# A mixture-of-experts stage: gathered expert slots in place of all experts on all tokens

## The chip, the cores and the metric

The kernel runs on one core of a Trainium2 chip. The metric is device microseconds of one execution, the median of several runs. Five engines work beside each other and meet at semaphores: TensorE (PE in the profile, its weight loads PEld), VectorE (DVE), ScalarE (ACT), GpSimd (POOL) and SyncE (SP), which issues most DMAs. POOL issues some DMAs too. PSUM, where TensorE writes, has eight banks: three "work" banks, three for attention scores and two for "values".

## The reference, cut to what matters

Four layers follow each other on x of 4 x 512 tokens of width 128: an attention with a compressed key/value, a pre-norm block (attention with 16 heads of 8, then a mixture of experts), a second plain attention with 16 heads of 8, and a gated feed-forward layer. After each, a residual is added. The experts:

```python
h2 = layernorm(x, ln2_g, ln2_b)
flat = h2.reshape(-1, d)                       # 2048 x 128
capacity = int(math.ceil(CAPF * N / E))        # 2.0 * 2048 / 8 = 512
gates = softmax(flat @ Wgate)
_, top_inds = top_k(gates, 2)
pos = cumsum(mask, axis=0) * mask - 1          # place of the token in its expert
keep = (pos < capacity) & mask
exp_in[e_flat, p_eff] = flat[t_flat]           # 8 experts x 512 slots
hmid = gelu(exp_in @ W1 + b1)                  # 128 -> 512
exp_out = hmid @ W2 + b2                       # 512 -> 128
moe[t_flat] += exp_out[e_flat, p_g] * gate
```

Each token has two experts out of eight. An expert takes its first 512 tokens; later ones are dropped. There are 4096 slots, two for each token.

## The kernel before, in words

A batch is 512 tokens, four tiles of 128. X holds the residual stream in SBUF, U the input of the pre-norm block. Each engine has its own program, written out by hand. The phases are A (first attention), B (second), M (experts), C (third) and F (feed-forward); A0, A1, A2 are the first batch's preparation, the loop over batches 0 to 2, and the last batch.

An attention batch is a loop of 43 steps (`STEPS`). In step n TensorE makes a tile of scores (`scores`, lines 796 to 816), a tile of products for row maxima that lies 15 tiles ahead (`max_scores`, 776), and the probabilities times the values of an earlier tile (`small_values_of`, 840). DVE takes the row maxima (1532), splits each group's maxima into three bf16 pieces (1552) and copies them, turned, into the operand rows (`turned`, 1566); TensorE's scores of a group wait for that copy (797 to 800). ACT makes exponentials (1285), POOL clears what is later than the query (1290 and 710). Beside it runs the preparation of the next batch. In the last batch of B there is none, and the first batch of the expert stage is prepared there (`first_routing`, lines 1172, 1411 and 1886): normalisation, logits, softmax, first and second choice, count, and the rounding of W1 into a high and a low part (1418, 1422, 1900). `less_peaks`, `first_choice`, `second_choice` and `kept_gates` (1808 to 1850) are chains of small DVE operations, each waiting for the one before.

The expert stage goes through four batches, and for each through eight experts (`experts`, lines 1115, 1403 and 1867). For one expert TensorE makes four hidden tiles of 128 x 512 tokens in three matmuls each (lines 1122 to 1124: high W1 by high input, low by high, high by low), ACT applies gelu (1407), TensorE multiplies by W2 (1110), and DVE adds the result, times the gate, to the accumulator (1861). A token's gate is 0 for experts that it did not choose. One expert's output product comes after the next expert's hidden tiles, so that gelu has time. Beside an expert's products run the next batch's normalisation and routing, and beside the last batch's experts C0, the preparation of the third attention: normalisation of batch 0, the q and k products, their split into three bf16 pieces (`plain`, 1931), the spill of the pieces to DRAM (`spill`, 597, from 661) and their loads as stacks QS and KS (608, 615). TensorE's first maxima of the third attention (`first_maxima`, 869, called at 1213) wait for all stacks. Each queue runs in the written order: SP's spills and loads, POOL's roots (`inverse_root`, 697).

## Time and profile before

| | us |
|---|---|
| median of 3 runs (1337.23 to 1338.48) | 1337.76 |
| the profiled execution | 1341.68 |
| its span, first to last instruction | 1339.2 |
| PE busy | 1207.6 |
| DVE busy | 896.8 |
| ACT busy | 656.6 |
| POOL busy | 364.7 |

The mean granted TensorE clock is 0.953. In the profile a row gives a start, a duration, the engine, the line of the kernel, the operation, and "out<-in"; in brackets stands the idle time before it and what ended that. Matmuls are pipelined, so the starts of two groups tell more than their durations.

### The profile page before, as it was taken

What the parts mean: (1) busy time and instruction counts of PE and PEld (TensorE: products, weight loads), DVE (VectorE), ACT (ScalarE), POOL (GpSimd) and SP (SyncE); (2) the same over time, 40 slices, a digit from 0 to 9 for tenths busy, and PEclk for the clock granted to TensorE, in tenths of its full rate; (3) what the DMA queues carried; (4) which work ended last, traced back from release to release, by engine and by line L of the source; (5) the groups of instructions that cost most, each with busy time, mean ns of one, the idle gap of its engine ahead of it and who ended that gap; (6) DMA issues with size and microseconds to landing.
All of it is one profiled execution on the core that took longest, in us unless ns stands there. A gap on an engine that the chain in (4) does not pass through costs nothing.

```text
span 1339.2 us, 24372 instructions
## 1 busy us (share of the span) xinstructions
PE 1207.6 (90%) x7568; PEld 806.6 (60%) x7600; DVE 896.8 (67%) x2381; ACT 656.6 (49%) x1132; POOL 364.7 (27%) x525
## 2 busy tenths in 40 slices
PE   6899989999998897788888889999999898989987
PEld 3477777777777675534343436888988444444434
DVE  3779878887886899587867672334333787876833
ACT  3367746755774564234343465545443244444542
POOL 2055434425542553122222221000000122222310
PEclk9799999999999897898989988999999699999999
DMA  5000000000000005421212100000003030313001
GB/s 129 1 1 2 1 1 0 0 0 1 0 0 16 1 21 116 125 76 28 67 35 67 36 1 1 1 0 0 0 1 85 19 85 19 84 39 98 1 1 31
DMA packets 51990, 39.87 MB, mean 30 GB/s; under 512 B 13092, under 2 KB 49488, under 8 KB 51920
## 3 DMA queue, kind: packets, MB, share of 16 engines
q1 hardware_dynamic: 51136, 38.66, 11.0%
q0 software_dynamic: 784, 0.38, 0.2%
q8 instruction: 31, 0.51, 0.2%
q14 instruction: 39, 0.32, 0.1%
HBM read 28.98 MB, written 9.44 MB: 29 GB/s over the span
## 4 chain that ended last, share of the span: by engine, by line
PE 68%; DVE 17%; issue 10%; ACT 2%; SPq 1%; DMA 1%; POOL 1%; DVEq 1%; POOLq 0%; ACTq 0%
PE values L849 9%; PE values L1110 9%; PE scores L811 8%; PE work L773 7%; PE values L835 7%; PE work L782 6%; PE scores L807 5%; DVE MX L1548 3%; PE work L1122 2%; PE work L1123 2%; PE work L1124 2%; PE scores L814 2%; PE work L951 2%; DVE sums L1595 1%; PE work L784 1%
## 5 line engine op out<-in xcount | busy, mean ns | idle before, releaser
L1290 ACT ACTIVATE PS<-scores 128x512 f32<-128x512 f32 x320 | 185.5, 599 | 224.2 <-PE scores L807 223.4
L705 POOL TENSOR_TENSOR PL<-full,PH 128x512 fp32r<-128x512 f32 x160 | 206.3, 1292 | 282.5 <-ACT PH L1266 282.4
L716 POOL TENSOR_SCALAR_AFFINE_SELECT PS<-PS 128x256 f32<-128x256 f32 (+1 forms) x320 | 119.7, 378 | 431.3 <-ACT PS L1290 430.7
L1548 DVE TENSOR_REDUCE MX<-work 128x1 f32<-128x512 f32 (+2 forms) x384 | 179.5, 506 | 60.2 <-PE work L784 57.0
L849 PE MATMUL values<-PS,VS 128*32 128x512 f32 (+3 forms) x1024 | 182.7, 463 | 1.5 <-POOL PS L716 1.2
L782 PE MATMUL work<-KS,QS 72*128 72x512 bf16 (+3 forms) x512 | 145.7, 326 | 23.2 <-DVE MX L1548 13.1
L1265 ACT ACTIVATE full<-scores 128x512 f32<-128x512 f32 x160 | 95.5, 597 | 134.7 <-PE scores L814 77.3
L1540 DVE CUSTOM_DVE_ANT_0 work<-work,causal 128x128 f32<-128x128 f32 (+3 forms) x256 | 120.5, 508 | 36.8 <-PE work L782 35.7
L807 PE MATMUL scores<-QS,KS 108*128 108x512 bf16 (+3 forms) x512 | 129.1, 317 | 6.3 <-ACT VS L1271 4.5
L1861 DVE SCALAR_TENSOR_TENSOR latent<-values,ge,latent 128x128 f32<-128x128 f32 x128 | 36.1, 344 | 132.6 <-PE values L1110 132.6
L1595 DVE RECIPROCAL sums<-sums 128x128 f32<-128x128 f32 x128 | 120.9, 945 | 0.0
L807 PEld LDWEIGHTS scores<-QS,KS 108*128 108x128 bf16 x512 | 39.0, 100 | 110.1 <-issue 58.7
L784 PE MATMUL work<-causal,identb 128*128 128x128 bf16 x512 | 103.6, 233 | 0.0
L811 PE MATMUL scores<-QH,latH 128*128 128x128 f32 (+3 forms) x256 | 95.6, 374 | 7.0 <-issue 5.7
L835 PE MATMUL values<-PH,VH 128*128 128x128 f32 (+3 forms) x256 | 93.0, 424 | 2.0 <-ACT yT L1282 2.0
L1266 ACT ACTIVATE PH<-scores 128x512 fp32r<-128x512 f32 x160 | 94.6, 591 | 0.0
L782 PEld LDWEIGHTS work<-KS,QS 72*128 72x128 bf16 x512 | 52.6, 103 | 59.0 <-DVE MX L1548 21.5
L849 PEld LDWEIGHTS values<-PS,VS 128*32 128x32 f32 x1024 | 44.7, 111 | 66.5 <-issue 43.8
L811 PE MATMUL scores<-QL,latH 128*128 128x128 f32 (+3 forms) x256 | 83.8, 327 | 0.0
L811 PE MATMUL scores<-QH,latL 128*128 128x128 f32 (+3 forms) x256 | 83.4, 326 | 0.0
L1407 ACT ACTIVATE full<-work,b1s 128x512 f32<-128x512 f32 x64 | 43.8, 689 | 76.4 <-PE work L1124 76.3
L835 PE MATMUL values<-PL,VH 128*128 128x128 f32 (+3 forms) x256 | 67.1, 323 | 0.0
(188 smaller groups left out, 2455.1 us busy)
## 6 DMA issues: line engine op xcount, KB each, us to landing
QS<-q_pieces SPq DMA_DIRECT2D x96, 96.0 KB
KS<-k_pieces SPq DMA_DIRECT2D x96, 96.0 KB
k_pieces<-piece SPq DMA_DIRECT2D x40, 128.0 KB, 2.4
q_pieces<-piece SPq DMA_DIRECT2D x24, 128.0 KB, 2.4
W<-in_w SPq DMA_DIRECT2D x1, 2048.0 KB
out<-X SPq DMA_DIRECT2D x4, 256.0 KB, 2.3
X<-in_x SPq DMA_DIRECT2D x1, 768.0 KB, 8.3
small<-in_w_small SPq DMA_DIRECT2D x1, 640.0 KB, 5.5
```

Source lines behind the costliest of these rows:

```text
L705: nc.gpsimd.tensor_tensor(PL[:, n % P_RING, :], full[:, n % FULL_RING, :], PH[:, n % P_RING, :].bitcast(F32), ALU.subtract).then_inc(s.low ...
L716: nc.gpsimd.affine_select(blocks, blocks, [[0, blocks.shape[1]], [1, P]], ALU.is_ge, nought, base=0, channel_multiplier=-1).then_inc(s.cau ...
L782: last = pe.matmul(bank[:, c:c + w], q(h, i * P, (i + 1) * P), k(h, 0, w), start=True, stop=added)
L807: last = pe.matmul(bank[:, c:c + w], passes[0][1](h, q0, q0 + P), passes[0][0](h, q0, q0 + w), start=True, stop=True)
L811: pe.matmul(bank[:, c:c + w], key(h, q0, q0 + P), q(h, q0, q0 + w), start=k == 0, stop=False)
L835: last = pe.matmul(pv[use % PV_BANKS][0:block.shape[1], T - w:T], block, part[:, n % P_RING, c:c + w], start=first, stop=final, skip_group ...
L849: last = pe.matmul(pv[g % PV_BANKS][row:row + COLS, T - w:T], VS[:, j, h, :], PS[:, slot, c:c + w], start=j == 0, stop=j == 2, skip_group_ ...
L1110: last = pe.matmul(pv[e % PV_BANKS][:, i * C:(i + 1) * C], hid2(e)[:, f, i * P:(i + 1) * P], W2[:, e * FT + f, :], start=f == 0, stop=f == ...
L1290: nc.scalar.activation(PS[:, n % PS_RING, :], st[n % ST_BANKS][:, :], ACT.Exp, scale=HD_S ** -0.5).then_inc(s.probs.sem, 1)
L1540: last = v.tensor_tensor_reduce(src[:, c:c + w], src[:, c:c + w], causal[:, T - w:T], 1.0, -3e38, ALU.add, ALU.max, MX[:, g % 2, i, h % GR ...
L1548: last = v.tensor_reduce(MX[:, g % 2, i, h % GROUP:h % GROUP + 1], src[:, c:c + w], AX_X, ALU.max, negate=True)
L1595: v.reciprocal(sums[:, p % 2, tokens], sums[:, p % 2, tokens]).then_inc(s.inverse.sem, 1)
```

## The change

Routing comes first for all tokens. Batches 0 to 2 (12 tiles, `ROUTED`) are routed together beside the last batch of B; batch 3 follows after that batch's output. From the count of a token within its expert come its two slots (`from_slot`), and from one-hot tables ("spots", 128 wide, and "ids") TensorE makes the list of each slot's token (`sources`). The normalised rows are written to DRAM (`rows_home`). POOL gathers 128 rows at a time with 32 indirect DMAs (`fetch`), TensorE transposes them, and each expert works on its 512 slots once. The results go to DRAM (`exp_out`), and POOL gathers them back with 32 indirect DMAs (`gather`), of which DVE adds two per token tile, times its weights, to X (`combine`). C0 comes after the experts. The diff, cut to its core:

```diff
-CONSTS, TABLES = 2, 6
-M_STEPS = 26
+CONSTS, TABLES = 3, 7
+FIRST_STEPS, LAST_STEPS = 50, 41
+ROUTED = (B - 1) * TILES
+SLOT_TILES = CAP // P
+CHOICES = 2
+ROUTE_NORM_STEPS = [3 * k for k in range(B - 1)]
+ROUTE_TURN_STEPS = [3 * k + 5 for k in range(B - 1)]
+LOGITS_STEP, PEAK_STEP, EXP_STEP, FIRST_CHOICE_STEP, SECOND_CHOICE_STEP, SUM_STEP, COUNT_STEP, SLOT_STEP = (
+    14, 15, 16, 18, 19, 21, 24, 25)
+SPOT_STEPS, FIRST_IDS_STEP, HOME_STEP = (26, 30, 40), 36, 38
-WEIGHT_STEP = 22
+WEIGHT_STEP = 24
...
 @block.sync
-            for dst, src in ((identf[:, :], ident_d), (order[:, :, :], order_d)):
+            for dst, src in ((identf[:, :], ident_d), (order[:, :, :], order_d), (spot[:, :], spot_d)):
...
+            sp.dma_start(b2s[:, :], b2.to_broadcast([P, EXPERTS * C])).then_inc(loaded_b2, 16)
+            for k in range(B - 1):
+                keep_rows(M0, k, k)
+            keep_rows(M1, 0, B - 1)
+            for e in range(EXPERTS):
+                sp.wait_ge(M1.evicted.sem, M1.evicted.at(0, e + 1))
+                sp.dma_start(exp_out[e * CAP:(e + 1) * CAP, :].rearrange("(i p) c -> p i c", p=P),
+                             OB[:, e % 2, :].rearrange("p (i c) -> p i c", c=C)).then_inc(rows_out[e % 2], 16)
...
 @block.gpsimd
+            def fetch(e, i):
+                nc.gpsimd.indirect_dma_start(
+                    XE[:, e, i, :], None, rows_home[:, :], bass.IndirectOffsetOnAxis(ap=sources[:, e, i:i + 1], axis=0)
+                ).then_inc(rows_in[e], 16)
+            inverse_root(M1, 0, 0)
+            pool.wait_ge(B2.pv.sem, B2.pv.at(0, PV_CALLS))
+            pool.wait_ge(rows_stored, 16 * B)
+            pool.wait_ge(M1.routed.sem, M1.routed.at(0, 1))
+            for e in range(EXPERTS):
+                for i in range(SLOT_TILES):
+                    fetch(e, i)
+            pool.wait_ge(M1.routed.sem, M1.routed.at(0, 2))
+            for k in range(2):
+                pool.wait_ge(rows_out[k], 16 * EXPERTS // 2)
+            for k in range(CHOICES * TILES):
+                gather(0, k)
             inverse_root(C0, 0, 0)
+            for b in range(1, B):
+                for k in range(CHOICES * TILES):
+                    gather(b, k)
...
 @block.tensor
+            def sources_of(s, of, k, batch):
+                pe.wait_ge(of.spots.sem, of.spots.at(0, k + 1))
+                for e in range(EXPERTS):
+                    for i in range(TILES):
+                        last = pe.matmul(to, spots[:, batch % 2, i, e, :], ids[:, t, e, :, :].rearrange("p a i -> p (a i)"),
+                                         start=i == 0, stop=i == TILES - 1)
+            def experts(s):
+                turn_slots(s, 0)
                 for e in range(EXPERTS):
+                    pe.wait_ge(s.inputs.sem, s.inputs.at(0, e + 1))
...
+                    if e + 1 < EXPERTS:
+                        turn_slots(s, e + 1)
                     if e >= 1:
+                        expert_out(s, e - 1)
+                expert_out(s, EXPERTS - 1)
...
+            for k in range(1, B - 1):
+                sources_of(M1, M0, k, k)
+            turn_rows(M1, 0, B - 1)
+            logits(M1, [B - 1])
+            count(M1, TILES)
+            sources_of(M1, M1, 0, B - 1)
+                experts(M1)
+                turn_h(C0, 0)
+                C0.work.wait_copied(pe, 0, "hT")
+                for name, w in third_products:
+                    product(C0, 0, name, w, hT[:, :])
                 stacked(C0, 0, range(GROUPS))
...
 @block.scalar
+            def take(s, e):
+                s.work.wait_ready(act, 0, f"x{e}")
+                nc.scalar.activation(EH[:, e % 2, :], src, ACT.Identity, bias=ln[:, 3:4], scale=ln[:, 2:3])
+                nc.scalar.activation(exact[e % 2], src, ACT.Identity, bias=ln[:, 3:4], scale=ln[:, 2:3])
...
 @block.vector
+            def spots_of(s, step, batch, first):
+                v.tensor_tensor(spots[:, batch % 2], expand(inside[:, first:first + TILES, :], P), table_row(iota[:, :], TILES),
+                                ALU.is_equal).then_inc(s.spots.sem, 1)
+            def evict(s, e):
+                dve.wait_ge(s.expert.sem, s.expert.at(0, e + 1))
+                bias = b2s[:, e * C:(e + 1) * C].rearrange("p (o c) -> p o c", o=1).to_broadcast([P, TILES, C])
+                v.tensor_tensor(OB[:, e % 2, :].rearrange("p (i c) -> p i c", c=C),
+                                pv[e % PV_BANKS][:, :].rearrange("p (i c) -> p i c", c=C), bias, ALU.add
+                                ).then_inc(s.evicted.sem, 1)
+            def combine(step, b):
+                dve.wait_ge(gathered[b], 16 * CHOICES * TILES)
+                for c in range(CHOICES):
+                    for i in range(TILES):
+                        last = v.scalar_tensor_tensor(X[:, t, :], G[:, b, c, i, :], weight[:, c, t:t + 1], X[:, t, :],
+                                                      ALU.mult, ALU.add)
...
+            spread_of(M1, 0, step, last_rows_of_U)
+            rows_normalised(M1, step, 0, B - 1)
+            for k in range(1, B - 1):
+                found_rows(M1, step, k)
+            less_peaks(M1, step, TILES)
+            first_choice(M1, step, TILES)
+            second_choice(step, TILES)
+            earlier_tiles(M1, step, TILES)
+            slots(M1, step, TILES, ROUTED)
+            spots_of(M1, step, B - 1, 0)
+            found_rows(M1, step, B - 1)
+            source_rows(M1)
+            homes(step, TILES, ROUTED).then_inc(M1.routed.sem, 1)
+            experts(M1)
...
+            combine(step, 0)
+            layernorm(C0, 0, c_step, 0, X[:, 0:TILES, :], H).then_inc(C0.normed.sem, 1)
+            combine(step, 1)
+            for w in range(2):
+                plain(C0, 0, c_step, w, 0)
+                plain(C0, 0, c_step, w, 1)
+            for b in range(2, B):
+                combine(step, b)
```

`rows_normalised` adds U to X and normalises U in place. `slots` turns the count into a slot and builds "ids" and "inside"; `homes` makes the slot numbers and weights.

## Rows read from the trace of the kernel before

**Rows 1.** Busy time by stage: PE, PEld, DVE, ACT, POOL, granted clock, DMA share, GB/s.

```profile
757.40:797.00 39.60, 33.72 (x234) 16.01 (x232) 31.58 (x97) 19.44 (x37) 10.23 (x27) 0.91 0.01 1
797.00:818.00 21.00, 16.49 (x90) 6.71 (x88) 6.25 (x12) 15.29 (x28) 6.79 (x15) 0.85 0.00 0
818.00:1042.40 224.40, 220.33 (x1506) 196.79 (x1506) 74.62 (x294) 102.74 (x146) 7.86 (x7) 0.99 0.06 16
1042.40:1062.00 19.60, 14.05 (x73) 7.71 (x74) 14.48 (x40) 3.11 (x5) 0.32 (x1) 0.62 0.00 0
```

**Rows 2.** Timeline at both ends of the expert stage: start, duration, instruction.

```profile
812.62 0.66 PE L858 MATMUL work<-identf,yT 128*128 128x128 f32 x4 [0.70 <-ACT yT L1299]
...
817.42 0.69 DVE L1905 TENSOR_TENSOR yT<-yT,work 128x512 f32<-128x512 f32 x1 [3.53 <-PE work L940]
...
818.17 0.79 PE L1122 MATMUL work<-hEH,W1H 128*128 128x512 f32 x1 [0.78 <-DVE yT L1905]
...
1042.46 0.38 PE L782 MATMUL work<-KS,QS 72*128 72x512 bf16 x1 [0.78 <-DMA KS<-k_pieces]
```

**Rows 3.** Timeline of DVE in the last batch's experts.

```profile
1031.89 1.13 DVE L1861 SCALAR_TENSOR_TENSOR latent<-values,ge,latent 128x128 f32<-128x128 f32 x4 [5.18 <-PE values L1110]
1038.22 1.13 DVE L1861 SCALAR_TENSOR_TENSOR latent<-values,ge,latent 128x128 f32<-128x128 f32 x4 [5.20 <-PE values L1110]
```

**Rows 4.** Timeline of DVE in one batch of experts: normalisation and routing.

```profile
934.18 0.85 DVE L1501 BATCH_NORM_STATS2 stats<-yT 128x6 f32 x4
...
935.77 0.17 DVE L1510 TENSOR_TENSOR veps<-mv,mean 128x4 f32<-128x4 f32 x1
937.06 1.12 DVE L1517 TENSOR_SCALAR H<-yT,mv,rstd 128x128 f32 x4 [1.12 <-POOL rstd L700]
...
963.38 0.19 DVE L1826 TENSOR_REDUCE lsum<-gates 128x4 f32<-128x32 f32 x1
...
967.85 0.17 DVE L1841 COPY before<-before 128x8 f32<-128x8 f32 x1
```

**Rows 5.** Groups by line: busy us, mean ns of one, idle before.

```profile
L1290 ACT ACTIVATE PS<-scores 128x512 f32<-128x512 f32 x320 | 185.5, 599 | 224.2 <-PE scores L807 223.4
...
L716 POOL TENSOR_SCALAR_AFFINE_SELECT PS<-PS 128x256 f32<-128x256 f32 (+1 forms) x320 | 119.7, 378 | 431.3 <-ACT PS L1290 430.7
...
L784 PEld LDWEIGHTS work<-causal,identb 128*128 128x128 bf16 x512 | 53.8, 105 | 15.1 <-issue 3.7
...
L700 POOL TENSOR_TENSOR rstd<-veps,neghalf 128x4 f32<-128x4 f32 x24 | 24.3, 1012 | 108.6 <-DVE veps L1510 108.6
...
L1728 DVE TENSOR_TENSOR piece<-rot,piece 128x512 bf16<-128x512 f32 x16 | 11.1, 692 | 0.6
...
L1086 PEld LDWEIGHTS work<-Wg,hT 128*128 128x128 f32 x32 | 4.1, 191 | 0.5 <-issue 0.3
```

**Rows 6.** Timeline of DVE and SP: C0's pieces, spills and stack loads.

```profile
1011.41 0.69 DVE L1937 COPY H<-work 128x512 f32<-128x512 f32 x1
...
1013.79 0.69 DVE L1728 TENSOR_TENSOR piece<-rot,piece 128x512 bf16<-128x512 f32 x1
...
1022.60 3.45 SPq L604 DMA_DIRECT2D k_pieces<-piece  x5
1027.87 1.13 SPq L612 DMA_DIRECT2D QS<-q_pieces  x3
```

**Rows 7.** Timeline of POOL at the start: its first and last of six loads.

```profile
1.88 0.77 POOL L695 DMA_DIRECT2D identb<-in_ident  x1 [0.32 <-POOL before L690]
...
4.74 0.58 POOL L695 DMA_DIRECT2D trib<-in_tri  x1
```

**Rows 8.** DMA issues: KB each, median us from issue to landing.

```profile
out<-X SPq DMA_DIRECT2D x4, 256.0 KB, 2.3
...
identb<-in_ident POOLq DMA_DIRECT2D x1, 32.0 KB, 2.8
...
trib<-in_tri POOLq DMA_DIRECT2D x1, 32.0 KB, 6.7
```

More of the change, by code:

```diff
@@ new lines, in program @@
+        own_row, own_tile, starts = spot[:, 0:1], spot[:, 1:1 + B * TILES], spot[:, 1 + B * TILES:]
+        iota = sb("iota", [P, P], BF16)
+        inside = sb("inside", [P, ROUTED, EXPERTS], BF16)
+        found = sb("found", [P, EXPERTS, 2, SLOT_TILES])
+        sources = sb("sources", [P, EXPERTS, SLOT_TILES], I32)
+        lmax = sb("lmax", [P, ROUTED])
+        lsum = sb("lsum", [P, ROUTED])
+        before = sb("before", [P, ROUTED + 1, EXPERTS])
+        maskb16 = sb("maskb16", [P, ROUTED, EXPERTS], BF16)
@@ new lines, in program, with table @@
+        before16 = sb("before16", [P, ROUTED, EXPERTS], BF16)
+        place = sb("place", [P, CHOICES, ROUTED])
+        weight = sb("weight", [P, CHOICES, B * TILES])
+        from_slot = sb("from_slot", [P, CHOICES, B * TILES], I32)
+        in_sums = iter(range(8))
+        def table(choices=1):
+            k = [next(in_sums) for _ in range(choices)][0]
+            flat = sums[:, :, :].rearrange("p a t -> p (a t)")
+            at = flat[:, k * ROUTED * EXPERTS:(k + choices) * ROUTED * EXPERTS]
+            if choices > 1:
+                return at.rearrange("p (a i e) -> p a i e", a=choices, e=EXPERTS)
+            return at.rearrange("p (i e) -> p i e", e=EXPERTS)
@@ L1099, in routed, with logits @@
-            def routed(s, b):
-                pe.wait_ge(s.inputs.sem, s.inputs.at(b, 1))
-            def expert_out(s, b, e):
+            def logits(s, batches):
+                for batch in batches:
+                    s.work.wait_copied(pe, 0, f"hT{batch}")
+                s.work.wait_free(pe, 0, "logits")
+                for k, batch in enumerate(batches):
+                    for i in range(TILES):
+                        t = k * TILES + i
+                        last = pe.matmul(work[s.work.bank("logits")][:, t * EXPERTS:(t + 1) * EXPERTS],
+                                         routed_hT[batch][:, i * P:(i + 1) * P], Wg[:, :], start=True, stop=True)
+                last.then_inc(s.work.ready.sem, 1)
@@ new lines, in source_rows, with homes @@
+            def source_rows(s):
+                v.scalar_tensor_tensor(sources[:, :, :], found[:, :, 1, :], float(P), found[:, :, 0, :], ALU.mult, ALU.add
+                                       ).then_inc(s.routed.sem, 1)
+            def homes(step, tiles, start):
+                both, each = chosen[:, :, 0:tiles, :], some[:, :, 0:tiles, :]
+                at, now = place[:, :, 0:tiles], slice(start, start + tiles)
+                step(v.tensor_tensor(each, both, twice(rank[:, 0:tiles, :]), ALU.mult))
+                step(v.tensor_reduce(at, each, AX_X, ALU.add))
+                v.tensor_copy(from_slot[:, :, now], at)
+                step(v.tensor_tensor(each, both, twice(lg[:, 0:tiles, :]), ALU.mult))
+                step(v.tensor_tensor(each, each, twice(gates[:, 0:tiles, :]), ALU.mult))
+                return v.tensor_reduce(weight[:, :, now], each, AX_X, ALU.add)
```

500 lines of the change are left out of this document (251 added, 249 removed).

## The prediction

> **What bounds the kernel now.** I read the busy table by stage first [rows 1]. From 818.0 to 1042.4 us, the expert stage, TensorE is busy 220.3 of 224.4 us at a granted clock of 0.99, DVE 74.6 and POOL 7.9: TensorE alone sets this stage, and it is dense. Before it, in the last batch of the second attention (757.4 to 818.0), DVE is nearly as busy as TensorE up to 797 (31.6 and 33.7 of 39.6) and nearly free afterwards (6.3 of 21.0). Then the timeline at the two ends of the stage [rows 2]: the last addition into U starts at 817.42, the first expert matmul at 818.17, and the first row maximum of the third attention at 1042.46. The piece that is rebuilt is 1042.46 - 817.42 = 225.0 us long, nothing in it is empty, and the third attention's normalisation, q/k products, pieces, spills and stack loads lie inside it beside the experts and cost almost nothing: the maxima wait 0.78 us for the last stack load.
>
> **What it removes.** 32 passes (4 batches x 8 experts) become 8 passes over 512 slots. One pass without routing beside it repeats every 6.33 us, from 1031.89 to 1038.22 [rows 3].
>
> **What it adds in front (t = 0 at the last addition into U).** Last batch alone, in DVE's order, with TensorE, ACT and POOL between:
> - the addition 0.7 [rows 2], statistics, POOL's root and the normalising 4.0, from 934.18 to 938.18 [rows 4]; the new addition into X fits into the 1.12 us wait for POOL: 4.7.
> - Beside that, TensorE multiplies spots by ids for two batches: 32 weight loads each at 0.105 (L784) [rows 5] and as many tiny matmuls, 3.3 a batch. The transposes queue behind both: 7.
> - transposes 0.7 (as at 812.62) [rows 2], ACT's copy 0.6 (L1290), 8 logit passes at 0.2 less overlap (L1086) [rows 5], 0.9, and semaphores: 9.5.
> - peaks, exponential, both choices and tile sums: 4.6 from lsum to the last copy, 963.38 to 968.02 [rows 4], plus 1.0 for peaks and the exponential: 15.2. The count and about eight small slot operations at 0.2 to 0.3: 18.
> - spots: one bf16 tensor_tensor of 4 x 8 x 128 = 4096 elements. The nearest row does 512 elements in 0.69 (L1728) [rows 5], so 0.16 fixed and 1.04 ns an element: 4.3. All its operands are bf16, where that row's are not, so half, 2.2, is the other end; one operand repeats along its innermost axis, so I take 4.3. Then 3.3 for the products and 0.5 for found and sources: 26.1.
> - four gathers at g each, 2.6 to landing, then transposes, two ACT copies, DVE's low part and semaphores, 2.9: first expert matmul at 31.6 + 4g.
>
> **The gathers.** The trace has no indirect transfer. g, POOL's time for one of 128 rows, is bounded below by a direct load of 128 rows, 0.58 [rows 7]. A gather must also read 128 indices. POOL's cheap passes take 0.38 and 1.01 (L716 and L700) [rows 5], so 0.96 to 1.59; I take the middle, g = 1.25. Landing: 2.3 to 2.8 for a transfer that finds the queue empty [rows 8], taken as 2.6. The upper end is one transfer at a time, 2.3 (out<-X) [rows 8]. Six POOL loads speak against that: issued from 1.88 to 5.32 us, the first lands at 4.7, the last at 4.74 + 6.7 = 11.4 [rows 7, 8], so five more land in 6.7 us, 1.35 each, and beside SP's loads.
> The Trainium skill (DMA: Bandwidth & Descriptors, "Anatomy of one DMA - SWDGE (gpsimd) path") fits one software transfer as 2.0 us fixed plus its bytes at 436 GB/s, an estimate of 2.15 us for 64 KB. Read as latency it agrees with the 2.8 us landing; read as a price for each in turn it would give 1326.
>
> **The eight passes.** 8 x 6.33 plus 7 transposes of 0.7, 55.5. TensorE, idle for some 35 us before, starts at the lower level as at 818.17 (0.79 for the first matmul against 0.4 later): 2. The second pass has no output product to hide its inputs, 2.2, and the last output waits for a gelu, 1: 61. The gathers keep up as long as 4g stays under a pass, to g near 1.8. Evictions (0.7 a pass) and stores hide under TensorE.
>
> **What it adds behind (T = last expert matmul).** Eviction 0.8; store, 0.6 to issue and 2.3 to land [rows 8]: 3.7. Eight gathers and landing: 6.3 + 8g. DVE adds eight 128x128 products at 0.28 [rows 3]: 8.7 + 8g. Normalisation 4.0: 12.7 + 8g. Now the order bites: DVE adds batch 1 before it touches q, and those gathers stand in POOL's queue behind the root of batch 0, so they land only at 14.2 + 16g and are added by 16.6 + 16g; the q and k products are ready long before. Pieces 2 x 3.07, from 1011.41 to 1014.48 [rows 6]: 22.8 + 16g. First k spill to first stack load 5.3, first stack load to first maximum 14.6 [rows 2, 6]: 42.7 + 16g, 62.7 at g = 1.25. All of this was hidden and now is bare. Batches 2 and 3 are added by 16.6 + 32g = 56.6, inside that. The first maxima are unchanged: 19.6 us with the clock at 0.62 already [rows 1].
>
> **The second attention's last batch.** Three batches are routed here instead of one. Up to row maximum 39, DVE gains two normalisations (2.9 each), three additions into X (0.75), eight tile sums (0.2), wider tables (1.1) and loses 2.1: some +9 on 31.6 busy of 39.6, of which waits absorb about 3: +6. After that come slots 4.0, two spots of 4.3 and eight low parts of W1, with the third turned maxima between them, which TensorE's scores need, and ACT waits for the low parts before it goes on with exponentials: DVE works 20 us where the schedule has 8; then 3 us of products on TensorE. Less what later idle time takes, I put the stage at +17, between +5 (half-price spots, stalls absorbed) and +25. Two more loads at the start (spot, iota): 0.6 [rows 7].
>
> **Sum.** 31.6 + 4g + 61 + 42.7 + 16g = 135.3 + 20g, 160.3 at g = 1.25, in place of 225.0: -64.7. Plus 17 and 0.6: -47.1. The profiled execution took 1341.7 with a span of 1339.2; the median of three is 1337.8. The difference is applied to the median: 1291.
>
> **Rivals.**
> - *Faster still (0.10).* spots at half price and gathers at the floor: 135.3 + 11.6 = 146.9, a further 2 off spots on the front, +9 in the attention: -70, 1267. For: DVE's copies of bf16 and the empty second half of the stage [rows 1]. Against: POOL must read indices.
> - *Transfers in turn (0.06).* A gather waits for the one before, g = 2.3. Above g = 1.8 POOL sets the end of the experts, 28.7 + 32g for the last landing and 13.1 of work, and above 1.6 the additions of batches 2 and 3 set the start of the maxima: 58.4 + 64g in all. At 2.3 it is 205.6, -1.8 with the 17.6: 1336, no change. Against it, the landings 1.35 apart.
> - *Slower (0.11).* POOL's software, not the transfer, sets g, index by index. 58.4 + 64g reaches 207.4, the break-even, at g = 2.33. The 64 issues stand at two places, before the experts and before the third attention, both bare. At g = 3, 250.4: 1381. For: there is no row, and four to five times a direct load is not much for software with 128 indices. Against: POOL's pass for the root, slow arithmetic on 128 rows, takes 1.01 [rows 5].
> The Trainium skill (GPSIMD Engine Reference, "Performance pitfalls for Q7 kernels") gives about 102 cycles for each small read, one per gather index, that does not overlap the next; an estimate from it, 128 x 85 ns = 10.9 us a gather, would mean 1886. No row here shows it.
> - *It does not do what it says.* 8 x 512 slots are exactly two for each of 2048 tokens, and no loop over batches is left round the experts; I give this nothing.
>
> **Chances and range.** The forecast (g 0.9 to 1.8, attention +10 to +25, 1276 to 1312) gets 0.65; g between 1.8 and 2.3 (1312 to 1335) 0.08. With the first rival that makes faster 0.83; within 0.2% (2.7 us, about what a measurement of this kernel can tell from no change) is the second, 0.06; slower the third, 0.11. The range 1268 to 1336 leaves out half of the first, half of the second and the third, 0.19.
>
> **What would show it.** Right: 8 passes of about 7 us, TensorE idle some 36 us in front and some 60 behind; POOL rows of indirect transfers near 1.25 us; spots rows near 4.3; DVE waiting for gathers before it adds batch 1; the second attention's last batch near 78 us. Wrong: gathers over 1.8 us, or row gaps in the eight passes that end on a gather; a last batch of 65 us or of 90.

## The result, and the profile after

The kernel after takes 1298.74 us (median of 4 runs, 1298.02 to 1299.39) where the kernel before takes 1338.05 (4 runs, 1337.23 to 1338.48): a ratio of 0.9707, with a 95% interval of 0.969 to 0.9724. The prediction was 1291 with a range of 1268 to 1336: the right sign, inside the range, 7.7 us too fast.

The profiled execution took 1298.02 us with a span of 1296.3, 42.9 less than before. First the busy time by stage, cut at the events that the prediction names: the first row maximum of the second attention's last batch, its row maximum 39, the last addition into U, the first expert matmul, the last eviction, and the first matmul of the third attention's maxima (columns as in [rows 1]).

```profile
756.64:804.32 47.68, 35.11 (x233) 16.89 (x234) 37.92 (x129) 17.81 (x32) 12.45 (x28) 0.89 0.06 18
804.32:843.62 39.30, 25.17 (x148) 10.44 (x144) 27.43 (x39) 17.65 (x33) 17.26 (x15) 0.76 0.00 1
843.62:879.26 35.64, 7.18 (x115) 6.07 (x115) 17.19 (x62) 3.22 (x5) 10.53 (x11) 0.50 0.22 20
879.26:937.50 58.24, 55.73 (x380) 50.52 (x380) 9.74 (x14) 31.87 (x47) 21.57 (x23) 0.97 0.29 61
937.50:1001.76 64.26, 4.75 (x9) 1.93 (x10) 18.80 (x58) 0.60 (x1) 31.49 (x33) 0.55 0.39 90
```

Where one row of before showed TensorE busy for 220 of 224 us [rows 1], three rows of after stand: two in which it is nearly idle (7.2 of 35.6, 4.8 of 64.3) and one of dense passes (55.7 of 58.2). The first two rows are the stage that pays. Cut at the same events, before had these two:

```profile
757.13:794.70 37.57, 31.79 (x218) 15.38 (x220) 29.92 (x92) 17.41 (x33) 9.97 (x26) 0.91 0.00 1
794.70:817.42 22.72, 18.56 (x106) 7.45 (x104) 7.61 (x18) 17.59 (x33) 7.09 (x16) 0.87 0.00 1
```

| piece, us of span | before | predicted | after |
|---|---|---|---|
| up to the last batch's first maximum | 757.1 | +0.6 | 756.6 |
| last batch to row maximum 39 | 37.6 | 43.6 | 47.7 |
| from there to the last addition into U | 22.7 | 33.7 | 39.3 |
| front, to the first expert matmul | | 36.6 | 35.6 |
| eight passes | | 61.0 | 58.2 |
| behind, to the first matmul of the maxima | | 62.7 | 64.3 |
| these three together | 225.0 | 160.3 | 158.1 |
| the rest | 296.7 | 296.7 | 294.5 |

The rebuilt piece gives -66.9 (-64.7 forecast), the last batch before it takes back 26.7 (17 forecast), the rest gives 2.7: -42.9. Of the 8 us between 1337.8 - 47.1 and 1298.7, 4.2 are in the span (1339.2 - 47.1 against 1296.3). The other 3.8 are how each span stands to its median: before's is 1.4 above it, after's 2.4 below.

**The gathers.** POOL's timeline ahead of the experts (start, duration, instruction):

```profile
867.36 1.08 POOL L782 DMA_INDIRECT XE<-rows_home,sources  x1 [19.79 <-DVE sources L1977]
868.75 0.96 POOL L782 DMA_INDIRECT XE<-rows_home,sources  x1 [0.30 <-issue]
870.02 0.94 POOL L782 DMA_INDIRECT XE<-rows_home,sources  x1 [0.30 <-issue]
871.26 0.94 POOL L782 DMA_INDIRECT XE<-rows_home,sources  x1 [0.30 <-issue]
```

The pitch, from one issue to the next, is 1.25 us, 0.94 busy and 0.30 between: the value taken. It is twice a direct load's 0.58 [rows 7] and leaves the break-even of 2.33 far off.

**Behind the experts**, DVE's timeline, the rows that wait and those that follow them:

```profile
937.50 0.69 DVE L2004 TENSOR_TENSOR sums<-values,b2s 128x512 f32<-128x512 f32 x1 [2.88 <-PE values L1210]
952.54 2.31 DVE L2024 SCALAR_TENSOR_TENSOR X<-G,weight,X 128x128 f32<-128x128 f32 x8 [14.35 <-DMA G<-exp_out,from_slot]
...
969.44 2.31 DVE L2024 SCALAR_TENSOR_TENSOR X<-G,weight,X 128x128 f32<-128x128 f32 x8 [10.36 <-DMA G<-exp_out,from_slot]
971.78 0.69 DVE L2091 COPY H<-work 128x512 f32<-128x512 f32 x1
...
993.80 2.31 DVE L2024 SCALAR_TENSOR_TENSOR X<-G,weight,X 128x128 f32<-128x128 f32 x8 [11.82 <-DMA G<-exp_out,from_slot]
1002.56 1.95 DVE L1620 TENSOR_REDUCE MX<-work 128x1 f32<-128x512 f32 x4 [6.44 <-PE work L854]
```

DVE waits 10.36 us for batch 1's gathers (969.44) and touches q only then (971.78), as the prediction said of the order. Batch 3's additions end at 996.1, 6.4 before the first reduction: they don't set the start here. The wait of 11.82 in front of them is not POOL's pitch alone: the last gather is issued at 986.92 and lands 6.8 us later, beside the loads of the stacks (issued from 984.47 to 994.42), where the first eight land in 2.4 to 2.6.

**The stage that cost more.** POOL's timeline in its second half, from row maximum 39 on, is the surprise:

```profile
811.05 3.48 POOL L759 TENSOR_SCALAR_AFFINE_SELECT PS<-PS 128x256 f32<-128x256 f32 x1 [1.06 <-ACT PS L1368]
816.39 0.41 POOL L759 TENSOR_SCALAR_AFFINE_SELECT PS<-PS 128x256 f32<-128x256 f32 x1 [1.85 <-ACT PS L1368]
818.86 5.88 POOL L759 TENSOR_SCALAR_AFFINE_SELECT PS<-PS 128x128 f32<-128x128 f32 x3 [2.07 <-ACT PS L1368]
...
831.22 4.43 POOL L759 TENSOR_SCALAR_AFFINE_SELECT PS<-PS 128x256 f32<-128x256 f32 x2 [0.47 <-ACT PS L1368]
```

A select is the pass that clears what is later than the query. One of 0.41 takes 3.48; of the three that take 5.88 the first takes 4.38, and of the two that take 4.43 the first takes 4.07. Beside them, on DVE:

```profile
809.64 4.62 DVE L1963 TENSOR_TENSOR spots<-inside,iota 128x4096 bf16<-128x4096 bf16 x1
814.19 0.88 DVE L2059 TENSOR_TENSOR W1La<-W,W1La 128x512 fp32r<-128x512 f32 x1
815.00 0.24 DVE L1679 RECIPROCAL inv<-work 128x16 f32<-128x16 f32 x1
815.28 0.29 DVE L1683 TENSOR_TENSOR yT<-work,inv 128x128 f32<-128x128 f32 x1
815.60 1.23 DVE L1644 COPY QS<-work 12x2048 bf16<-12x2048 bf16 x1
...
818.67 4.42 DVE L1963 TENSOR_TENSOR spots<-inside,iota 128x4096 bf16<-128x4096 bf16 x1
...
830.55 4.46 DVE L1963 TENSOR_TENSOR spots<-inside,iota 128x4096 bf16<-128x4096 bf16 x1
```

Each of these three slow selects starts inside a spots operation and ends 0.2 to 0.3 us after it, for example 811.05 + 3.48 = 814.5 against 809.64 + 4.62 = 814.3. The Trainium skill (SBUF — State Buffer, "Who interferes with whom") says that a DVE instruction with two SBUF inputs contends with a GpSimd instruction that reads SBUF, and calls the port pair that they share an exclusive lock. The rows agree: the select goes on when the spots operation is over. The forecast priced the spots by DVE's time alone, and the third of these tables (830.55) not at all. TensorE's rows show who pays:

```profile
816.89 1.03 PE L877 MATMUL scores<-QS,KS 108*128 108x512 bf16 x2 [6.01 <-DVE QS L1644]
823.99 1.61 PE L919 MATMUL values<-PS,VS 128*32 128x512 f32 x4 [2.25 <-POOL PS L759]
835.34 2.77 PE L919 MATMUL values<-PS,VS 128*32 128x384 f32 x12 [3.72 <-POOL PS L759]
```

Its values wait for the selects, 2.25 and 3.72 us, and its scores 6.01 for the turned maxima that stand behind the spots on DVE (the copy at 815.60).

### The profile page after: what moved, and what is told of

Its sections match the earlier page's. It is cut to its first block, busy times and chain, and to the rows that moved or that the text cites. A ratio compares the mean times of both kernels' runs of the same rounds, so it can differ in the third digit from the quotient of the medians.

```text
span 1296.3 us, 21903 instructions
## 1 busy us (share of the span) xinstructions
PE 1062.8 (82%) x6620; PEld 674.6 (52%) x6652; DVE 894.8 (69%) x2276; ACT 589.7 (45%) x1038; POOL 432.9 (33%) x586
## 4 chain that ended last, share of the span: by engine, by line
PE 58%; DVE 21%; issue 11%; DMA 3%; POOL 2%; SPq 2%; ACT 2%; DVEq 1%; POOLq 0%; ACTq 0%
PE values L919 9%; PE scores L881 9%; PE values L905 7%; PE work L843 7%; PE work L852 6%; PE scores L877 4%; DVE MX L1620 3%; PE values L1210 2%; PE scores L884 2%; PE work L1021 2%; DVE sums L1667 1%; PE work L854 1%; PE scores L882 1%; DMA W<-in_w 1%; DVE work L1612 1%
## 5 line engine op out<-in xcount | busy, mean ns | idle before, releaser
L759 POOL TENSOR_SCALAR_AFFINE_SELECT PS<-PS 128x256 f32<-128x256 f32 (+1 forms) x320 | 131.1, 414 | 396.1 <-ACT PS L1368 395.6
L852 PE MATMUL work<-KS,QS 72*128 72x512 bf16 (+3 forms) x512 | 146.2, 328 | 63.9 <-DMA KS<-k_pieces 42.8
L1745 DVE TENSOR_TENSOR QL<-work,QH 128x512 fp32r<-128x512 f32 x64 | 44.0, 688 | 31.4 <-ACT QH L1404 31.2
L852 PE MATMUL work<-latH,QH 128*128 128x512 f32 (+3 forms) x184 | 63.1, 412 | 3.0 <-DVE VL L1751 2.3
```

The costliest lines, as they stand in the source:

```text
L759: nc.gpsimd.affine_select(blocks, blocks, [[0, blocks.shape[1]], [1, P]], ALU.is_ge, nought, base=0, channel_multiplier=-1).then_inc(s.cau ...
L852: last = pe.matmul(bank[:, c:c + w], q(h, i * P, (i + 1) * P), k(h, 0, w), start=True, stop=added)
```

## The experiments

Eleven kernels ran, all changes of the kernel after. The table gives medians, ratios to before with intervals, and pieces of each profiled execution: a first half of the last batch, b second half, c front, d passes, e from the last eviction to DVE's first row maximum of the third attention, f from there to the end. (DVE's first reduction is the better mark than TensorE's first matmul where DVE is late, as it turned out.) The median is of all executions of a kernel, the pieces are of one.

| kernel | median | ratio | a | b | c | d | e | f |
|---|---|---|---|---|---|---|---|---|
| after | 1298.74 | 0.971 (0.969 to 0.972) | 47.7 | 39.3 | 35.6 | 58.2 | 65.1 | 293.7 |
| spots in four | 1299.48 | 0.973 (0.970 to 0.975) | 47.5 | 36.2 | 36.0 | 61.1 | 65.2 | 293.8 |
| third spots late | 1295.08 | 0.969 (0.966 to 0.973) | 47.8 | 35.3 | 35.8 | 58.2 | 65.1 | 293.5 |
| low parts of W1 late | 1295.71 | 0.971 (0.968 to 0.974) | 46.5 | 35.3 | 35.7 | 60.3 | 64.5 | 292.6 |
| no additions | 1295.34 | 0.968 (0.965 to 0.971) | 47.0 | 39.3 | 35.8 | 58.3 | 63.6 | 294.0 |
| order | 1295.86 | 0.967 (0.964 to 0.969) | 49.2 | 40.5 | 35.9 | 58.2 | 58.3 | 296.7 |
| doubled gathers | 1326.66 | one run | 47.6 | 39.2 | 35.9 | 58.2 | 94.5 | 292.6 |
| scalar spots | 1299.34 | 0.970 (0.968 to 0.973) | 47.8 | 36.9 | 36.9 | 60.0 | 64.6 | 293.7 |
| parts together | 1292.10 | 0.965 (0.962 to 0.967) | 49.4 | 38.4 | 36.8 | 60.1 | 54.3 | 296.8 |
| quarter norms | 1296.17 | 0.966 (0.962 to 0.971) | 41.5 | 40.4 | 35.6 | 60.7 | 63.9 | 295.6 |
| best | 1278.15 | 0.955 (0.952 to 0.958) | 46.7 | 33.7 | 35.6 | 60.8 | 50.7 | 297.6 |
| warm TensorE | 1297.29 | 0.969 (0.965 to 0.973) | 46.6 | 38.9 | 35.3 | 60.3 | 65.0 | 293.9 |

Where a kernel does not touch a piece, a is 46.6 to 49.4, b 38.9 to 40.5, d 58.2 to 61.1, e 63.6 to 65.2 and f 292.6 to 296.8. Changes inside that are told as such. The highest a, 49.2 and 49.4, come from the two profiles in which TensorE's granted clock in that piece was 0.80 and not 0.85 to 0.89, with no more DVE work (37.5 and 37.6 us).

**Spots in four**

```diff
-                v.tensor_tensor(spots[:, batch % 2], expand(inside[:, first:first + TILES, :], P), table_row(iota[:, :], TILES),
-                                ALU.is_equal).then_inc(s.spots.sem, 1)
+                for i in range(TILES):
+                    last = v.tensor_tensor(spots[:, batch % 2, i:i + 1], expand(inside[:, first + i:first + i + 1, :], P),
+                                           table_row(iota[:, :], 1), ALU.is_equal)
+                last.then_inc(s.spots.sem, 1)
```

> The spots operation of 4096 elements is cut into four of 1024. Theory A (DVE's own time lengthens the second attention's last batch): DVE does the same work and some 0.3 us more in fixed cost a table, so the stage stays at 87 us or grows by 1. Theory B (while the long operation runs, POOL's selects stand still and TensorE waits for them): POOL gets in between the pieces, the selects beside it last under 1.5 us in place of 3.5 to 4.4, and the stage falls by 3 to 5 us, most of it at its end.

The selects in POOL's timeline of this run, at the same places:

```profile
811.45 1.40 POOL L759 TENSOR_SCALAR_AFFINE_SELECT PS<-PS 128x256 f32<-128x256 f32 x1 [1.08 <-ACT PS L1368]
...
819.45 1.18 POOL L759 TENSOR_SCALAR_AFFINE_SELECT PS<-PS 128x128 f32<-128x128 f32 x1 [2.07 <-ACT PS L1368]
```

DVE has 1.4 us more to do in the second half (28.8 busy, 27.4 in after), but a select now waits for one quarter and no longer for a whole table: 1.40 for 3.48, and 1.18 for 4.38. The second half falls by 3.1 to 36.2, the whole last batch by 3.3, as theory B said. The profiled execution as a whole gains nothing, because the passes took 2.9 more; they come up again in the last section.

**Third spots late, and low parts of W1 late.** In the first, the third table is built after the last division; in the second, the eight roundings of W1 begin at step 32.

```diff
-                    if n == SPOT_STEPS[k]:
+                    if k < 2 and n == SPOT_STEPS[k]:
...
             attention(B2, 0, step, GROUP, first_routing, None)
+            spots_of(M0, m_step, 2, TILES * 2)
```

```diff
-WEIGHT_STEP = 24
+WEIGHT_STEP = 32
```

> The third spots table is made after DVE's last division of the batch, while it waits for the output product, no longer beside the last selects. Theory B: the last value products come 3.7 us earlier, the wait of 3.5 us for the output takes the table, and what is left of it (about 1 us) delays the addition into U: the stage falls by 2.5 to 3.5 us. Theory A gives the same sign but by the idle time alone: the table moves from one place in DVE's list to another, and since DVE waited 4.5 us for TensorE right behind it, the gain is 0 to 1.

> The rounding of W1 starts eight steps later (32 in place of 24). Theory A (between steps 24 and 32 DVE has more work than the schedule has time, and ACT waits for W1's low parts before it goes on with exponentials): the copy of the third turned maxima comes 2 to 3 us earlier, ACT's waits for low parts vanish from the exponentials, the work falls into later idle time: the stage falls by 3 to 6 us. Rival C (TensorE's lower clock and its own extra products set the second half): no change, within 1 us.

Each takes 4.0 off the second half. In the first the last two selects take 0.90 together in place of 4.43:

```profile
832.85 0.90 POOL L759 TENSOR_SCALAR_AFFINE_SELECT PS<-PS 128x256 f32<-128x256 f32 x2 [0.47 <-ACT PS L1368]
```

It also moves DVE's own 4.4 us to a place where DVE waited, so by itself it does not separate the two theories; the spots in four do. In the second DVE reaches the copy of the turned maxima 9.3 us after row maximum 39 (812.14), in after 11.3; rival C, that TensorE alone sets the second half, falls. Neither is told from after by the medians alone (1295.1 and 1295.7, with intervals that overlap): the verdict is the stage's.

**No additions, and quarter norms: the first half.** The first leaves out the additions of U to X for batches 0 to 2. The second leaves those out too, and does statistics and normalising for one tile of four.

```diff
+                few = TILES if batch == B - 1 else 1
-                step(v.tensor_tensor(home, home, rows, ALU.add))
-                normalised(s, 0, k, rows, rows).then_inc(s.normed.sem, 1)
+                if batch == B - 1:
+                    step(v.tensor_tensor(home, home, rows, ALU.add))
+                normalised(s, 0, k, rows, rows, few).then_inc(s.normed.sem, 1)
```

> The additions of U into X for batches 0 to 2 are left out (the residual is then missing for these batches). That is 3 x 0.7 us of DVE in the first half of the stage. Theory A (DVE sets the first half, to the last row maximum, 47.6 us): it falls by 2 us or a little more. Rival (TensorE sets it, DVE's additions fall into its waits): 0 to 0.5 us. A time below by the same amount.

> For batches 0 to 2, statistics and normalising are done for the first of four tiles alone, and the addition of U to X is left out; those rows are then not normalised, so the outputs are not the reference's. DVE loses 3 x (0.65 + 0.83 + 0.7) = 6.5 us in the first half of the second attention's last batch; TensorE, ACT, POOL and the DMAs keep all their instructions. Theory (the prediction's +6 there was DVE's own work less what waits absorb, and the +10 measured is the same with nothing absorbed): the stretch to row maximum 39 falls from 47.7 to 41 to 43. Rival (the work is one part and TensorE, which runs at the lower granted clock after the waits that the bursts make, is the other; the run without the additions lost 2.1 us of work for 0.7): it falls by 1 to 3, and DVE's waits for the maxima of TensorE grow by what was removed. Profiles of kernels that do not touch this stretch have given 47.5 to 49.4.

2.1 us less work gave 0.7, which is inside the spread of an untouched first half (46.6 to 49.4) and decides nothing. The first half with quarter norms:

```profile
757.61:799.07 41.46, 33.08 (x234) 16.63 (x234) 31.72 (x108) 17.71 (x32) 11.96 (x28) 0.91 0.07 20
```

DVE is busy 31.7 where it was 37.9, and the stretch falls from 47.7 to 41.5: 6.2 for 6.2. So the waits absorb next to nothing of this work; 41.5 is inside the theory's range and far from the rival's 1 to 3. The saved time hardly shows in the median (1296.2): in that profile the passes and the rest took 2.5 and 1.9 more.

**Order**

```diff
-            combine(step, 1)
             for w in range(2):
                 plain(C0, 0, c_step, w, 0)
                 plain(C0, 0, c_step, w, 1)
-            for b in range(2, B):
+            for b in range(1, B):
                 combine(step, b)
```

> The q and k pieces of the third attention are made before the two slot outputs of batch 1 are added to X; nothing else moves. Theory (the prediction's 'now the order bites': 16 of the 32 return gathers stand on the path only because DVE adds batch 1 before it touches q): the pieces start when the k product is ready, about 964.6 on the clock of the profile of after, in place of 971.8, so the stretch from the last expert eviction to the first row maximum falls from 64.3 to about 57.5 us, whole kernel -6 to -7. Rival (DVE is not what the stacks wait for; the spills and stack loads on SP or the last gathers set the start of the maxima): the stretch stays within 1.5 us of 64.3, or stops at the last combine, which ends at 996.1 in after, where that comes after the last stack load (then -4 to -5).

DVE's timeline at the start of the maxima:

```profile
997.07 2.31 DVE L2024 SCALAR_TENSOR_TENSOR X<-G,weight,X 128x128 f32<-128x128 f32 x8 [9.40 <-DMA G<-exp_out,from_slot]
999.42 1.95 DVE L1620 TENSOR_REDUCE MX<-work 128x1 f32<-128x512 f32 x4
```

Piece e falls by 6.8, as the theory said, and the next bound shows at once, the last combine that the rival names: the first reduction follows batch 3's additions without a gap. TensorE began its first product at 997.05. The last gather was issued at 990.57 and landed 6.4 us later, where the first ones land in 2.4 to 2.6. By this, an estimate, landing in 2.6 would have ended the additions at 995.6, out of the way of the first reduction. The whole kernel did not give the forecast 6 to 7: its median is 2.9 under after's, the intervals overlap, and in the profile a, b and f are 1.6, 1.2 and 2.9 longer.

**Doubled gathers**, each of the 32 return gathers issued twice:

```diff
                 gather(0, k)
+                again(0, k)
...
-                dve.wait_ge(gathered[b], 16 * CHOICES * TILES)
+                dve.wait_ge(gathered[b], 32 * CHOICES * TILES)
```

> Each of the 32 return gathers is issued twice, into the same rows of G; the gathers in front of the experts stay as they are. This is a pitch of 2.5 us a gather behind the experts. The prediction's formula above a pitch of 1.6 is 16.6 + 32g for this stretch, 96.6 against 62.7 at 1.25 (64.3 measured): +32 to +34, kernel near 1331, with the maxima waiting for the additions of batch 3. Rival (the pitch of 1.25 is half the transfer and half POOL's issue, so that repeated gathers overlap more closely): under +25. Rival on the other side (the DMA queues fill up and the pitch grows with the number in flight): over +40.

Two rows of POOL's timeline and two of DVE's:

```profile
941.50 0.94 POOL L800 DMA_INDIRECT G<-exp_out,from_slot  x1 [33.72 <-DMA exp_out<-sums]
942.75 0.94 POOL L791 DMA_INDIRECT XE<-exp_out,from_slot  x1 [0.31 <-issue]
...
1029.84 2.31 DVE L2036 SCALAR_TENSOR_TENSOR X<-G,weight,X 128x128 f32<-128x128 f32 x8 [14.89 <-DMA XE<-exp_out,from_slot]
1032.19 1.95 DVE L1632 TENSOR_REDUCE MX<-work 128x1 f32<-128x512 f32 x4
```

The pitch stays at 1.25 with 64 gathers in the place of 32. It stays there too when more of them are under way: gathers issued while the stack loads were issued (1003.98 to 1013.98) landed 3.9 to 6.7 us after their issue, so that up to five were under way at a time, where the first 16 landed after 2.4 to 2.6, two at a time. So it is POOL's issue that sets the pitch. The additions of batch 3 end 94.4 us after the last eviction; the formula 16.6 + 32g with 2.5 for g, less the eviction's 0.8, gives 95.8. Piece e grows by 29.4, not 32 to 34, since after stood at 65.1 and not at 62.7. For the 32 gathers behind the experts the slower rival's slope holds; the 32 in front were not doubled. It is one execution, but 29.4 is far outside the spread of e.

**Scalar spots**, 32 comparisons with a number per partition in place of one operation:

```diff
+                for i in range(TILES):
+                    for e in range(EXPERTS):
+                        last = v.tensor_scalar(spots[:, batch % 2, i, e, :], iota[:, :], inside[:, first + i, e:e + 1], None,
+                                               ALU.is_equal)
```

> The one spots comparison of 4096 elements a table becomes 32 comparisons of the iota row with one number per partition (128 elements each), same output. Theory (a spots table costs 4.5 us because its operand that repeats along the innermost axis keeps DVE at one element a cycle, and POOL's selects stand still through it): a table takes 2.0 to 3.2 us, the head before the first expert matmul falls from 35.6 to 33.5 to 34.5 us, POOL's selects stay under 1.5 us, and the second half of the second attention's last batch falls by 3 to 5 us from 39.3; kernel -4 to -7. Rival (32 short operations cost their fixed part each, some 0.1 us or more): a table takes 4.5 us or longer, the head is the same or up to 1 us longer, and only the selects gain.

```profile
810.11 5.64 DVE L1965 TENSOR_SCALAR spots<-iota,inside 128x128 bf16<-128x128 bf16 x32
...
858.53 5.29 DVE L1965 TENSOR_SCALAR spots<-iota,inside 128x128 bf16<-128x128 bf16 x32
```

The rival holds: DVE's timeline has 5.29 to 5.96 a table, 0.17 to 0.19 for each operation of 128 elements, more than the 4.5 of one operation. The front grows by 1.2. The selects beside the tables go back to 0.37 to 0.46, and the second half gains 2.4, although DVE works longer: a second time the gain comes from the selects and not from DVE's own time.

**Parts together, and the best.** The first has the order, the scalar spots, the late third table, four of batch 1's gathers ahead of the root, and first maxima that wait for two groups' stacks. The best goes back to one operation a table, moves W1's low parts to step 32 as well, and lets DVE add batch 3 after the first maxima:

```diff
+            for b in range(1, B - 1):
+                combine(step, b)
             first_maxima(C0, c_step)
+            combine(step, B - 1)
```

> Together: the order of the first run of this call, the spots of the third, the third table's spots after the last division of the second attention, four of batch 1's eight gathers ahead of the root of the third attention's first batch, and the first maxima waiting for the stacks that they read alone. Theory (the parts lie one behind the other on the path and add up): second attention's last batch 80 to 83 us in place of 87.0, head 33.5 to 35, stretch behind the experts 50 to 55 in place of 64.3, kernel -14 to -20 against after, near 1280. Rival (what is shortened is given back by TensorE's granted clock or by the gathers of batches 1 to 3, which end at 993.8 in after whatever the order): -6 to -10, with the first maximum near the last gather.

> Together: pieces of q and k before batch 1's additions, batch 3's additions after the first row maxima, four gathers of batch 1 ahead of the root, the first maxima waiting for the stacks of two groups alone, the third spots table after the last division, W1's low parts eight steps later; spots as one operation a table, as in after. Theory (in the run of the parts together the first row maximum of DVE stood behind batch 3's gathers, which POOL ends at its pitch of 1.25 whatever the order): the first maximum of DVE comes 50 us after the last expert eviction in place of 65.1 in after and 54.3 in that run, the last batch of the second attention is 80 to 84 us, the passes stay at 58: kernel -14 to -19 against after, near 1282. Rival (the clock takes back what is saved, as in the passes of the two runs with cut spots): -8 to -12, with more than 60 us for the passes or more than 295 us from the first maximum to the end.

The parts together fell on the rival (6.6 under after by the medians): the first reduction again stood behind batch 3's additions (piece e 54.3), whose last gather landed 7.5 us after its issue, and the scalar spots cost their 1.2 in front. The last batch, forecast at 80 to 83, took 87.8 and gained nothing: a was 49.4, and the third table of 5.28 after the last division did not fit into the wait there and held up the last addition into U, which followed it without a gap. That named the next edit. The best's DVE rows:

```profile
966.17 2.32 DVE L2027 SCALAR_TENSOR_TENSOR X<-G,weight,X 128x128 f32<-128x128 f32 x8
972.05 2.37 DVE L2027 SCALAR_TENSOR_TENSOR X<-G,weight,X 128x128 f32<-128x128 f32 x8 [3.56 <-DMA G<-exp_out,from_slot]
984.92 1.95 DVE L1623 TENSOR_REDUCE MX<-work 128x1 f32<-128x512 f32 x4 [10.51 <-PE work L856]
...
997.05 2.32 DVE L2027 SCALAR_TENSOR_TENSOR X<-G,weight,X 128x128 f32<-128x128 f32 x8
```

The first reduction now waits for TensorE's products and the stacks (10.51), and the additions of batch 3 fill a wait after the maxima (997.05). Piece e is 50.7 and the last batch 80.4, as forecast, and the kernel takes 1278.15 us, ratio 0.9552 (0.9519 to 0.9584): 20.6 under after by the medians and 59.1 under the 11 runs of before beside it (1337.26). It beats both. The profiled execution, 1284.26, is the slowest of the six and no typical one. It shows both signs of the rival, 60.8 for the passes and 297.6 from the first maximum to the end, so that 3.8 of the 14.4 that left e came back behind it; its span is 13.8 under after's. Which pieces are shorter in the four executions near 1277 is not on record.

**Warm TensorE**, products that nobody reads, 20 ahead of the first slot transposes and 130 between the k product and the maxima:

```diff
+            def warm(n):
+                for k in range(n):
+                    pe.matmul(st[0][:, :], identb[:, :], causal[:, :], start=True, stop=True)
```

> The kernel of after with products that nobody reads, 128x512 bf16 into a scores bank, where TensorE has nothing to do: 20 ahead of the first slot transposes and 130 between the k product and the first maxima. Nothing is left out. Theory (the bare waits that the change made cost a second time, because TensorE leaves them at the lower granted clock): the granted clock of the first 20 us after the first row maximum goes from 0.50 to over 0.9, the stretch from the first maximum to the first copy of batch 1's q product falls from 28.6 to 25 to 27 us, the eight passes fall from 58.2 to 56 to 57; kernel -3 to -6. Rival (there DVE's reductions and ACT set the pace and the clock is no matter): the stretch is 28 or more, passes 58, kernel within 1.5. If the clock did not rise under these products, the 130 would take 56 us at 0.43 and end after the stacks, +15 to +20.

Granted clock (third number from the right) in three stretches of 5 us, the last one with the first maxima:

```profile
985.00:990.00 5.00, 4.95 (x24) 2.29 (x24) 0.00 (x0) 0.00 (x0) 1.63 (x2) 1.00 0.81 183
995.00:1000.00 5.00, 0.00 (x0) 0.00 (x0) 0.03 (x1) 0.00 (x0) 0.00 (x0) 0.66 0.70 129
1000.00:1005.00 5.00, 4.37 (x23) 2.77 (x24) 3.56 (x8) 0.00 (x0) 0.00 (x0) 0.50 0.00 0
```

The same in two stretches of the kernel before, the first of them with its first maxima:

```profile
1040.00:1045.00 5.00, 3.25 (x28) 2.33 (x26) 3.14 (x9) 0.00 (x0) 0.00 (x0) 1.00 0.16 36
1050.00:1055.00 5.00, 2.76 (x17) 1.26 (x14) 4.19 (x13) 0.00 (x0) 0.00 (x0) 0.50 0.00 0
```

The clock rose under the products, which ended at 992.9, and was back at 0.50 when the maxima began 7.8 us later. The 20 products in front of the transposes fared alike: they ended at 869.4, the granted clock was 1.00 from 868 to 872 and 0.50 from 874 to 878, and the first expert matmul at 876.18 ran at the lower level. The passes took 60.3, not the forecast 56 to 57. So the run did not set up what it was for, at either place, and its theory is untested.

The kernel before says something of the maxima. It went into them at a granted 1.00, had 0.72 in the next 5 us and 0.50 from 1050 to 1065: from DVE's first reduction to its first copy of batch 1's q product it took 28.9 us (1043.68 to 1072.61), after 27.8 (1002.56 to 1030.36), this run 28.2. To enter at the higher level gains nothing if the clock falls as it does there. What the stretch would take at the higher level throughout no run shows: DVE is busy 22.1 of its 27.8 us in after and TensorE 23.4, so it is not shown which sets its pace. A run with products up to the last moment was not made.

## Why the prediction was right, and where it was off

- **The passes and what they replace.** Eight passes for 32, with idle stretches of 35.6 and 64.3 on either side. Right within 3 us each. The 58.2 of the passes is the shorter of two forms (last section); seven other profiles have 60.0 to 61.1, nearer to the forecast 61.
- **The gathers.** g = 1.25, taken as the middle between bounds, was met exactly; that is luck within a range that was right. Landing is 3.1 and 2.8 us at the median in the list of DMA issues, against 2.6 taken from [rows 8], but up to 6.8 beside the stack loads, which the formula for batch 3 leaves out. "Transfers in turn" and the slower rival fall with g; the doubled gathers show the formula for the return gathers above 1.6 to hold within 1.4 us. The 10.9 us worked out from the Trainium skill (GPSIMD Engine Reference, "Performance pitfalls for Q7 kernels") is not what these gathers do: 1.25.
- **The spots.** 4.3 predicted (its two figures, 0.16 us and 1.04 ns an element, add up to 4.4), 4.42 to 4.62 measured. The half price of "Faster still" was not there. That the repeated operand is the reason, as the prediction has it, no run shows: the one that took it away went over to 32 short operations and paid for each.
- **Where the order bites.** Right: the order run took 6.8 off that stretch, and what stood behind it was batch 3's additions.
- **The failed step** is the term of the second attention's last batch: +17 with an upper bound of +25, measured +26.7. The batch took 87.0 us, nearer to the 90 that the prediction called a sign of being wrong than to its 78.
  - First half, +6 forecast, +10.1 measured. The work was sized about right: DVE's busy time rose by 8.0 (29.9 to 37.9) where +9 was forecast. What failed is "of which waits absorb about 3": DVE's idle time rose too, from 7.7 to 9.8, and with quarter norms 6.2 us less work gave 6.2.
  - Second half, +11 forecast (what 17 leaves), +16.6 measured. DVE is busy 27.4 there, where the prediction reckons with 20 for what it lists: it counts two spots tables, and the third (830.55, 4.46) and the slot numbers and weights ahead of it (828.52 to 830.52) stand in no term. And it prices the tables by DVE's time alone, while each also stops a select of POOL that TensorE's values wait for: with the tables cut in four, and no less work for DVE, the half is 3.1 shorter. Moving the third table gives back 4.0. So does moving the low parts of W1, which stand ahead of the turned maxima; that wait the prediction had named. The two moves together, in the best, give 5.6, so their gains overlap.
- **What offset it.** The other pieces came out shorter than forecast: the rebuilt piece by 2.2, the rest by 2.2, and the 0.6 for two more loads does not show (the last batch's first maximum comes at 756.6, in before at 757.1). In the span the total is therefore off by 4.2 us, and not by the 9.7 of the failed term: that much of the closeness is luck. The rest was taken as unchanged; its 2.2 is not told apart from the spread (piece f, 292.6 to 297.6).

## What to carry to other kernels

When work moves from a saturated engine to one with idle time, price not only its own duration but what it locks and what is queued behind it: here a 4.5 us VectorE operation with two SBUF inputs held up a GpSimd select for 3.5 to 4.4 us, and the cost came out two engines further on, in TensorE's waits. The indirect gathers of this kernel cost POOL's pitch of 1.25 us each, so what decides is where they stand in that queue and which waits are written ahead of independent work: reordering, with fewer stacks to wait for, took 14.4 us off the stretch behind the experts, of which 3.8 came back in the rest of that profile. After each such move look at what the first instruction behind it now waits for: once batch 1's additions were out of the way it was batch 3's, and one more run was needed to move those too.

## What the runs showed of the hardware that was not expected

- The eight passes take 58.2 to 58.3 us in some kernels and 60.0 to 61.1 in others that do not touch them, and TensorE's timeline shows two forms. In after the matmuls of the first pass begin 0.43 apart, at the lower granted level (1.2 GHz), and reach 0.23, at the higher (2.4 GHz), in the third of its four hidden tiles (881.99 to 882.87; a tile takes 1.28 at the lower level and 0.69 at the higher); after a wait of 2.48 for the second pass' input they go on at 0.23. Where the rise came later, in the run with quarter norms at the end of the fourth tile, the second pass began at the lower level again behind the same wait, and rose at 886.7. Busy time of that run in two stretches from 4.95 us behind its first expert matmul on (granted clock 0.84 and 0.80, where after has 1.00 and 1.00 at the same distance from its own):

```profile
880.00:885.00 5.00, 2.52 (x10) 1.81 (x9) 0.69 (x1) 2.18 (x4) 3.78 (x5) 0.84 0.18 52
885.00:890.00 5.00, 5.00 (x30) 4.37 (x29) 0.00 (x0) 3.93 (x6) 3.78 (x5) 0.80 0.29 52
```

  The second form took back the gain of the spots in four in its profile. The four other kernels at 58.2 or 58.3 show the first form; the seven at 60 and above have matmuls 0.43 apart in the second pass. What decides was not tried.
- The time of the best goes with its mean granted clock: its six runs took 1276.2 to 1278.4 us at 0.914 to 0.916 and 1283.5 and 1284.3 at 0.911. In after, whose four runs lie within 1.4 us, no such order shows (0.904 to 0.910). In the profiled runs of order, parts together and best the third attention ran at 0.97, 0.94 and 0.94 in three stretches of 60 us from 1060 on, where after has 1.00, 0.97 and 0.97. Why is open.
- The pitch of an indirect gather, 1.25 us, did not change with their number, 32 or 64, nor with their landing time. The landing time did change: 2.4 to 2.6 us for the first eight behind the experts, 6.4 to 7.5 for the last one in after, order and parts together, which was under way while the loads of the stacks were issued. In the run with doubled gathers it rose with those loads to 6.7 and was back at 2.6 to 3.6 behind them.
